# A graph layer over 206,250 edges: the gather's waits, the place of the messages and the array rows of the first layer are changed

**Profile.** The page is one execution under the profiler, slowest core; times in us unless marked ns, Lnnn a source line. Parts: engine busy times, 40 slices in busy tenths (PEclk is TensorE's granted clock), DMA queues, the critical chain, the costliest instruction groups (busy, mean ns, idle before and its releaser), DMA issues.

```text
span 2211.8 us, 38948 instructions
## 1 busy us (share of the span) xinstructions
PE 2167.1 (98%) x12104; PEld 1913.3 (87%) x12104; DVE 2096.0 (95%) x4152; ACT 1593.5 (72%) x3112; POOL 1679.6 (76%) x1679
## 2 busy tenths in 40 slices
PE   4999999999999999999999999999999999999997
PEld 4888888888888888888888888888888888888886
DVE  7899999999999999999999999999999999999997
ACT  7577777777777777777777777777777777777774
POOL 6777777777777777777777777777777777777774
PEclk9999999999999999999999999999999999999999
DMA  9554455545554555455545555455545554545552
GB/s 315 162 159 148 152 159 157 157 149 156 163 158 151 153 164 159 152 154 159 157 151 153 160 157 153 151 158 161 154 151 160 159 154 152 158 153 161 155 160 72
DMA packets 136360, 349.31 MB, mean 158 GB/s; under 512 B 32018, under 2 KB 58324, under 8 KB 136148
## 3 DMA queue, kind: packets, MB, share of 16 engines
q0 software_dynamic: 77376, 211.39, 32.2%
q1 hardware_dynamic: 58772, 135.37, 18.8%
HBM read 333.82 MB, written 12.82 MB: 157 GB/s over the span
## 4 chain that ended last, share of the span: by engine, by line
PE 93%; DVE 2%; POOL 2%; issue 1%; DMA 1%; ACT 1%; SPq 0%; DVEq 0%; ACTq 0%; POOLq 0%
PE bank L856 30%; PE bank L872 16%; PE bank L850 8%; PE bank L852 8%; PE bank L854 8%; PE bank L828 8%; PE bank L829 8%; PE bank L903 2%; PE bank L889 2%; POOL x_sba L374 1%; POOL hx L585 1%; DVE bank L694 1%; PE bank L879 1%; PE bank L896 1%; DVE mhl L704 0%
## 5 line engine op out<-in xcount | busy, mean ns | idle before, releaser
L585 POOL DMA_INDIRECT hx<-gather_table,sidx x1612 | 1641.0, 1018 | 494.4 <-issue 465.9
L856 PE MATMUL bank<-wc,hf 128*128 128x256 f32 x3224 | 957.9, 378 | 0.0
L850 PE MATMUL bank<-wcr,hh 128*128 128x256 f32 x1612 | 706.8, 438 | 0.0
L694 DVE SCALAR_TENSOR_TENSOR bank<-bank,gt,hx 128x256 f32<-128x256 f32 x1612 | 677.1, 482 | 16.3 <-PE bank L856 12.1
L602 ACT COPY bank<-c 128x512 f32<-128x512 f32 x802 | 444.8, 587 | 184.4 <-DVE mhl L704 184.4
L704 DVE SCALAR_TENSOR_TENSOR mhl<-bank,mhl 128x512 fp32r<-128x512 f32 x806 | 517.1, 683 | 23.6 <-ACT mhl L609 19.1
L595 ACT ACTIVATE hh<-bank 128x512 fp32r<-128x512 f32 x403 | 240.9, 598 | 381.8 <-PE bank L829 379.6
L856 PEld LDWEIGHTS bank<-wc,hf 128*128 128x128 f32 x3224 | 492.0, 188 | 0.0
L609 ACT ACTIVATE mhl<-bank 128x512 fp32r<-128x512 f32 x806 | 449.8, 607 | 26.1 <-DVE bank L694 23.4
L852 PE MATMUL bank<-wcr,hh 128*128 128x256 f32 x1612 | 452.3, 281 | 0.0
L854 PE MATMUL bank<-wcr,hl 128*128 128x256 f32 x1612 | 450.4, 279 | 0.0
(11 more groups left out here) (103 smaller groups left out, 1222.8 us busy)
## 6 DMA issues: line engine op xcount, KB each, us to landing
raw<-in_attr_m SPq DMA_DIRECT2D x202, 512.0 KB
hx<-gather_table,sidx POOLq DMA_INDIRECT x1612, 2.8
x_sba<-in_x SPq DMA_DIRECT2D x12, 512.0 KB, 8.8
gather_table<-x_sba SPq DMA_DIRECT2D x12, 512.0 KB, 7.8
xt<-in_x SPq DMA_DIRECT2D x48, 128.0 KB
out<-xt SPq DMA_DIRECT2D x48, 128.0 KB
dst_i<-in_dst_m SPq DMA_DIRECT2D x1, 805.5 KB
sidx<-in_src_m SPq DMA_DIRECT2D x1, 805.5 KB
```

The costliest lines, as they stand in the source:

```text
L585: eng.indirect_dma_start(out=hx[:, u % NX, j, :], out_offset=None, in_=tables, in_offset=bass.IndirectOffsetOnAxis(ap=sidx[:, t:t + 1], ax ...
L694: last = eng.scalar_tensor_tensor(out=b, in0=b, scalar=gt[:, t:t + 1], in1=hx[:, u % NX, 2 * q + j, :], op0=ALU.mult, op1=ALU.add)
L850: eng.matmul(o, hh[:, u % 2, e0:e0 + P], wcr[:, 0, :], start=False, stop=False, skip_group_check=seeded)
L856: last = eng.matmul(o, hf[:, u % 2, e0:e0 + P], wc[:, 1, :], start=False, stop=(j == 1), skip_group_check=seeded)
```

**Starting point.**

- median of 3 runs: 2214.47 us (2211.24 to 2214.50)
- profiled execution, its own time: 2213.49 us
- its span in the trace: 2211.8 us
- PE matmul busy: 2167.1 us (98%)
- VectorE busy: 2096.0 us (95%)
- ScalarE busy: 1593.5 us (72%)
- GpSimd busy, idle before its gathers: 1641.0 us, 494.4 us
- chain that ended last, by engine: PE 93%, DVE 2%, POOL 2%
- granted TensorE clock, mean: 0.995

**Task.**

```
x: (6250, 256)   src, dst: (206250,), sorted by dst   edge_attr: (206250, 65)
h        = max(layernorm(x), 0)
polarity = clip(edge_attr[:, 0:1], 0, 1);  raw = edge_attr[:, 1:]
e        = relu(raw @ W_e1.T + b_e1) @ W_e2.T + b_e2
edge_emb = (e * (polarity + 0.01)) @ W_le.T + b_le
msg      = relu(h[src] + edge_emb)
aggr     = segment_sum(msg, dst, 6250)
t        = layernorm((h + aggr) @ W_g1.T + b_g1) * ln_g + ln_b
out      = x + relu(t) @ W_g2.T + b_g2
```

**Patch.** The first layer of a unit used K=128 rows of the array: 64 rows for the high part of the attributes and 64 for the low part and the bias, with 512 columns. Now the attributes lie in two halves of 64 rows, one for each half of the unit's edges, and each product (high x high, low weight x high, high x low) is a matmul of 64 rows and 256 columns; the two halves write different PSUM banks. The bias is given to ScalarE's activation, which now writes the whole hidden layer to SBUF (`hf`) and copies its first half to `hh`. `total` writes its sum over the gathered rows in SBUF instead of PSUM; the messages are formed from there, one unit later, with one instruction for four tiles in place of two for two tiles each. GpSimd waits only for the `hx` buffer, which is released by the low part of the message. Segment sums come two units later in the loop instead of one.

```diff
@@ gather (GpSimd) @@
-                        if u >= NX and u % NW == 0:
-                            eng.wait_ge(r_t, 2 * (u + NW - 1 - NX) + 2)
-                        if u >= LEAD:
-                            eng.wait_ge(r_l2, 2 * (u - LEAD) + 2)
+                        if u >= NX:
+                            eng.wait_ge(r_ml, u - NX + 1)
@@ split of the attributes: raw, rhi and rlo have half the columns @@
-            eng.tensor_tensor(rlo[F:P, u % NM, :], part(u)[F:P], rhi[F:P, u % NM, :].bitcast(F32),
+            eng.tensor_tensor(rlo[:, u % NM, :], part(u), rhi[:, u % NM, :].bitcast(F32),
                               ALU.subtract).then_inc(r_rl, 1)
@@ ScalarE @@
-                        eng.wait_ge(r_l1, 2 * u + 1)
-                        eng.activation(hh[:, u % 2, :], LA[0][:, :], ACT.Relu).then_inc(r_hh, 1)
-                        eng.wait_ge(r_l1, 2 * u + 2)
-                        eng.activation(hf[:, u % 2, :], LA[1][:, :], ACT.Relu).then_inc(r_hf, 1)
+                        eng.wait_ge(r_l1, u + 1)
+                        for k in range(2):
+                            eng.activation(halves(hf[:, u % 2, k, :]), feature(k), ACT.Relu, bias=b1[:, k:k + 1]).then_inc(r_hf, 1)
+                        eng.wait_ge(r_hf, 2 * u + 1)
+                        eng.copy(hh[:, u % 2, :], hf[:, u % 2, 0, :]).then_inc(r_hh, 1)
 
                     def seed(u):
-                        eng.wait_ge(r_ml, 2 * (u - 2) + 2)
                         for q in range(2):
+                            eng.wait_ge(r_t, 2 * (u - 2) + q + 1)
                             eng.copy(LB[(2 * u + q) % 4][:, :].rearrange("p (j n) -> p j n", j=2),
...
-                    def message_high(u, q):
-                        if u >= 2:
-                            eng.wait_ge(r_sg, u - 1)
-                        eng.wait_ge(r_t, 2 * u + q + 1)
-                        eng.activation(mh[:, u % 2, 2 * q:2 * q + 2, :],
-                                       LB[(2 * u + q) % 4][:, :].rearrange("p (j n) -> p j n", j=2),
-                                       ACT.Relu).then_inc(r_mh, 1)
+                    def message_high(u):
+                        if u >= 3:
+                            eng.wait_ge(r_sg, u - 2)
+                        eng.wait_ge(r_t, 2 * u + 2)
+                        eng.activation(mh[:, u % 3, :, :], hx[:, u % NX, :, :], ACT.Relu).then_inc(r_mh, 1)
@@ VectorE @@
-                        eng.scalar_tensor_tensor(out=hl[:, u % 2, :], in0=LA[0][:, :], scalar=0.0,
-                                                 in1=hh[:, u % 2, :].bitcast(F32),
-                                                 op0=ALU.max, op1=ALU.subtract).then_inc(r_hl, 1)
+                        eng.tensor_tensor(hl[:, u % 2, :], hf[:, u % 2, 0, :], hh[:, u % 2, :].bitcast(F32),
+                                          ALU.subtract).then_inc(r_hl, 1)
...
-                            last = eng.scalar_tensor_tensor(out=b, in0=b, scalar=gt[:, t:t + 1],
-                                                            in1=hx[:, u % NX, 2 * q + j, :],
+                            x = hx[:, u % NX, 2 * q + j, :]
+                            last = eng.scalar_tensor_tensor(out=x, in0=b, scalar=gt[:, t:t + 1], in1=x,
                                                             op0=ALU.mult, op1=ALU.add)
...
-                        if u >= 2:
-                            eng.wait_ge(r_sg, u - 1)
-                        for q in range(2):
-                            eng.wait_ge(r_mh, 2 * u + q + 1)
-                            eng.scalar_tensor_tensor(out=ml[:, u % 2, 2 * q:2 * q + 2, :],
-                                                     in0=LB[(2 * u + q) % 4][:, :].rearrange("p (j n) -> p j n", j=2),
-                                                     scalar=0.0,
-                                                     in1=mh[:, u % 2, 2 * q:2 * q + 2, :].bitcast(F32),
-                                                     op0=ALU.max, op1=ALU.subtract).then_inc(r_ml, 1)
+                        eng.wait_ge(r_mh, u + 1)
+                        eng.scalar_tensor_tensor(out=ml[:, u % 3, :, :], in0=hx[:, u % NX, :, :], scalar=0.0,
+                                                 in1=mh[:, u % 3, :, :].bitcast(F32),
+                                                 op0=ALU.max, op1=ALU.subtract).then_inc(r_ml, 1)
@@ order of VectorE's loop, without the node tiles @@
-                        raw_low(u + 3); onehot(u + 1); total(u, 0); total(u, 1); hidden_low(u + 2); message_low(u)
+                        hidden_low(u + 2); total(u, 0); total(u, 1); raw_low(u + 3); message_low(u - 1); onehot(u - 1)
@@ order of ScalarE's loop, without the node tiles @@
-                        hidden_high(u + 2); message_high(u, 0); message_high(u, 1); raw_high(u + 4); seed(u + 2)
+                        hidden_high(u + 2); message_high(u - 1); raw_high(u + 4); seed(u + 2)
@@ TensorE @@
+                        if u >= 1:
+                            eng.wait_ge(r_hf, 2 * u)
                         for k in range(2):
-                            if u >= 1:
-                                eng.wait_ge(r_hf if k else r_hl, u)
-                            eng.matmul(LA[k][:, :], w1r[:, 0, k * P:k * P + P], rhi[:, u % NM, :], start=True, stop=False)
-                            eng.matmul(LA[k][:, :], w1r[:, 1, k * P:k * P + P], rlo[:, u % NM, :],
-                                       start=False, stop=True).then_inc(r_l1, 1)
+                            for i, (w, r) in enumerate(((0, rhi), (1, rhi), (0, rlo))):
+                                for h in range(2):
+                                    last = eng.matmul(LA[h][:, D * k:D * k + D], w1r[F * h:F * h + F, w, k * P:k * P + P],
+                                                      r[F * h:F * h + F, u % NM, :], start=(i == 0), stop=(i == 2))
+                        last.then_inc(r_l1, 1)
...
-                        second_layer(u); first_layer(u + 2); segment(u - 1)
+                        second_layer(u); first_layer(u + 2); segment(u - 3)
```

More of the change, by code:

```diff
@@ L32 @@
 NX = 4
-NW = 1
-LEAD = 3
 NM = 4
@@ L41 @@
 ASIDE = 4
-COUNT = 12
+COUNT = 14
+BACK = 2
 OWN = 9
@@ L48, with gnn @@
 NODE_GROUPS = [(4 * g, min(4, NT - 4 * g)) for g in range((NT + 3) // 4)]
-def gnn(nc, x, src, dst, src_m, dst_m, pol_m, pol, first, attrT, attr_m, W_e1T, b_e1, b_e1r, W_e2, b_e2, W_leT, b_le,
+def gnn(nc, x, src, dst, src_m, dst_m, pol_m, pol, first, attrT, attr_m, W_e1T, b_e1, W_e2, b_e2, W_leT, b_le,
         W_g1T, b_g1, ln_g, ln_b, W_g2T, b_g2, out):
@@ L62, in sem @@
             return c.enter_context(nc.semaphore(name))
-        bank = [ctx.enter_context(nc.psum_tensor(f"bank{i}", [P, 512], F32)) for i in range(8)]
+        pair = ctx.enter_context(nc.psum_tensor("pair", [P, 2, 512], F32))
+        bank = [pair[:, 0, :], pair[:, 1, :]]
+        bank += [ctx.enter_context(nc.psum_tensor(f"bank{i}", [P, 512], F32)) for i in range(2, 8)]
         ident = sb("ident", [P, P])
@@ L97, in setup @@
             wle = sb("wle", [P, 2, D], F32, c)
-            btmp = sb("btmp", [P, D], F32, c)
-            btmr = sb("btmr", [P, D], F32R, c)
             bg1 = sb("bg1", [1, D], F32, c)
@@ L120, in setup @@
                 (w1[0:F, :], W_e1T), (w1[F:P, :], W_e1T),
-                (btmp[0:1, :], b_e1r[None, :]), (btmp[32:33, :], b_e1r[None, :]),
                 (b1[:, :], b_e1),
@@ L155, in gpsimd @@
                 eng.memset(g2r[:, :].bitcast(F32), 0.0).then_inc(s_m, 1)
-                eng.memset(w1r[:, 1, :].bitcast(F32), 0.0).then_inc(s_m, 1)
                 eng.iota(iota_i[:, :], pattern=[[1, P]], base=0, channel_multiplier=0).then_inc(s_io, 1)
@@ L159, in gpsimd @@
                 eng.wait_ge(s_z, 3)
-                eng.wait_ge(s_m, 6)
+                eng.wait_ge(s_m, 5)
                 eng.wait_ge(s_io, 2)
@@ L190, in vector @@
                 eng.wait_ge(s_w, 16 * len(loads))
[L191 to L195, removed]
+                eng.wait_ge(s_m, 5)
+                link(eng, eng.tensor_copy(w1r[:, 0, :], w1[:, :]))
                 yield
-                eng.tensor_tensor(w1r[F:P, 0, :], w1[F:P, :], w1r[F:P, 1, :].bitcast(F32), ALU.subtract)
-                eng.tensor_tensor(w1r[32:33, 1, :], btmp[32:33, :], btmr[32:33, :].bitcast(F32),
-                                  ALU.subtract).then_inc(s_wt, 1)
+                eng.tensor_tensor(w1r[:, 1, :], w1[:, :], w1r[:, 0, :].bitcast(F32), ALU.subtract).then_inc(s_wt, 1)
                 yield
@@ L401, in gnn @@
         r_load = [sem(f"r_load{i}") for i in range(NR)]
-        r_one = sem("r_one")
         r_rh = sem("r_rh")
@@ L407, in gnn @@
         early = ExitStack()
-        raw = sb("raw", [P, NR, 1024], F32, early)
-        rhi = sb("rhi", [P, NM, 512], F32R, early)
-        rlo = sb("rlo", [P, NM, 512], F32R, early)
+        raw = sb("raw", [P, NR, 512], F32, early)
+        rhi = sb("rhi", [P, NM, 256], F32R, early)
+        rlo = sb("rlo", [P, NM, 256], F32R, early)
```

(109 more changed lines are left out.)

**After the run.** Change in run time: +13.2%.

The kernel after takes 2503.96 us (median of 8 runs, 2497.62 to 2515.20) against 2213.52 us before: ratio 1.1316, 95% interval 1.1297 to 1.1335. It is slower by 290 us. The profiled execution took 2508.53 us, its span in the trace is 2506.8 us. The mean granted TensorE clock was 0.993 of full speed, 0.995 before, so the clock is not the cause.

The account below looks back on a forecast made before the run. The prediction took TensorE to bound the units, with GpSimd beside it at the same pace. From 2214 us it took some 60, about 56 of them from the first layer, to reach about 2155 us, range 2095 to 2250 us.

Parts of the forecast that it names:

- The first layer saves 0.14 us a unit: On TensorE, six first-layer pairs take 0.78 us against 0.92, saving 0.14 us in each of 403 units, about 56 us.
- rival for a slower kernel: On TensorE, pair halves don't run together: 1.40 us instead of 0.92, 0.48 us more per unit, 2410 us; chance of slower 0.24.
- The ring: On ScalarE and VectorE, a new ring of hidden layer, low part, totals and seeds, near 5 us a unit, may cost some.
- About one gather in four is stretched by a hidden wait for TensorE: On GpSimd, about one gather in four takes 1.3 to 1.5 us instead of 0.94, read as a hidden wait for TensorE.
- floor of 2095 us for GpSimd: On GpSimd, 1612 unstretched gathers need 2015 us; with about 80 us of start and end, no time below 2095 us.
- VectorE gets relief: On VectorE, sums no longer return to PSUM (4 x 0.482 us); low parts become one instruction instead of 2 x 0.683 us.

**Why the prediction was wrong.**

Forecast was 2155 us; 2504 us were measured. The main cause, about 172 of the 290 us, is that TensorE now waits on VectorE's new program order: with every fourth gather left out, so that GpSimd holds nothing up, the kernel still took 2450 us, against 2278 us with the new first layer alone. Half of that, 85 us, is shown by an edit: with the low part of the attributes formed at the head of VectorE's loop again, as before, the time fell from 2450 to 2365 us with a quarter of the gathers left out, and from 2504 to 2393 us with all of them. The other 87 us (2365 against 2278) come with the new messages and their order. By the traces 83 of them lie in the some 100 units in which TensorE transposes a window of sums or a layernormed node tile: there it waits 62 us in place of 3.5 for VectorE, which forms both behind the messages. No run moved these steps alone, so that the order is what delays them is argued and not shown.

The other parts of the 290 us: the first layer on 64 rows costs 65 us on TensorE (2278 against 2213 us with it alone), and the gathers 54 us (2504 against 2450 us). The parts were measured one on top of the other, in this order, and are not prices that add up in another order. With the low part at the head, the gathers are worth 27 us (2393 against 2365 us, by single runs 9 to 39). The new messages alone, without the new first layer, take 2303 us, paced by the gathers. So the two halves of the change cost 65 and 90 us by themselves, and some 135 us come only when both are in. With the messages alone TensorE waited 30 us for the low part of the attributes, with both 147 us. The hidden layer then reaches VectorE after 1.8 us of ScalarE's work in place of 0.6 us, which lengthens the loop of waits by an estimated 1.2 us.

Step by step:

- *The first layer saves 0.14 us a unit, since its halves run together on separate rows.* That the halves run together was right: a pair takes 0.11 to 0.12 us until the next. The term had the wrong sign: second layer, first layer and segment sums together take 5.15 in place of 4.98 us a unit, 0.17 us more instead of 0.14 less. By starts the block itself takes 0.22 us less, but it begins 0.28 us later behind the second layer and the segment sums take 0.11 us longer. The forecast put the way into and out of the split array at nothing. The forecast's rival for a slower kernel, halves that don't run together (2410 us), did not happen. The Trainium skill, page "TensorEngine Tiling (Array Packing)", section "Key Properties", says that a change of the tiling mode drains TensorE; the traces agree in that the way in and out costs more than the pairs save, 0.17 us a unit in all; no run here tells a drain from weight loads that are no longer hidden.
- *The ring (a closed loop of waits) of hidden layer, low part, totals and seeds comes near 5 us and may give some back.* This step failed worst. The forecast's sum gave it no price. There was a ring, but it ran through the low part of the attributes and the next first layer, which the forecast did not look at: behind the totals, the low part that the next first layer needs waits for the hidden layer of the unit before. With every fourth gather left out it measured about 5.5 us from hidden layer to hidden layer in a unit without a node tile, and the kernel took 5.9 us a unit in the mean ((2450 - 80) / 403, with some 80 us of start and end).
- *About one gather in four is stretched by a hidden wait for TensorE, which the change removes.* Wrong. Where GpSimd does wait for a buffer the trace shows it as idle time (847 us with a quarter of the gathers left out); in the kernel before, no gap ahead of a gather behind the first was over 0.3 us. The stretch, on one gather in five over the whole trace, is a hold: a gather with a VectorE instruction of two SBUF inputs under way 0.13 us after its start ends 0.82 us after that instruction. The change put two more instructions of this kind into each unit, and the gathers' excess, their time over 0.95 us, rose from 113 to 405 us in sum. With one operand of the low part of the hidden layer taken from PSUM, and nothing else changed but a wait and the bias left out of that part, the hold on it fell from 48.8 us to nothing and the kernel took 2451 us instead of 2504. The forecast's floor of 2095 us for GpSimd (1612 gathers of 1.25 us and 80 us) took the hold as gone; with the 113 us of the kernel before the same sum is about 2208 us, next to the 2213 measured. So by this estimate a shorter first layer had little to win as long as the hold stayed. The Trainium skill, page "SBUF — State Buffer", section "Who interferes with whom", states that a VectorE instruction with two SBUF inputs contends with a GpSimd instruction that reads SBUF; the trace agrees: of the excess in the kernel before, 0.3 us fell on totals with an operand in PSUM and 110.5 us on the two kinds of instruction with both in SBUF.
- *VectorE gets relief.* Its busy time fell from 2096 to 1911 us, but the time did not follow: VectorE then waited 498 us for the hidden layer from ScalarE, in place of 18.

**What to carry to other kernels.**

Before an instruction is moved in the order of one engine, follow what it feeds: a small operand of a later unit that is put behind a long wait ties the engine that it feeds to a ring within one unit. Time saved by packing half-height matmuls has to be set against one entry and one exit per block; six pairs did not pay for them here (5.15 against 4.98 us a unit). And when several engines are near their limit, a removed limit shows the next one close by: cut the suspect's work in a run before believing the chain, which here named GpSimd and its issue for 92% when it stood only 54 us above the next limit.

**What the runs showed of the hardware.**

- A gather of 128 rows holds GpSimd for 0.95 us, with 0.30 us of issue between two. If a VectorE instruction with both inputs in SBUF runs 0.13 us after its start, it ends 0.82 us after that instruction, or after the next one of the kind if that follows at once; this was so for four kinds of instruction. With one input in PSUM it ends on time: 177 and 178 gathers began under a low part of the hidden layer that read PSUM, and none was held.
- How much such holds cost is a matter of phase: low part of the attributes, low part of the message and one-hot matrix held the gathers for 352 us in the kernel after (272.8 + 40.9 + 37.9) and for about 200 us in the kernel with the new messages and the old first layer.
- Six pairs of matmuls on 64 rows each, between matmuls on 128 rows, cost 0.17 us a unit more than the four matmuls on 128 rows that they replaced (5.15 against 4.98 us for second layer, first layer and segment sums), though a pair inside the block takes 0.11 to 0.12 us.
- Totals that write 128x256 values to SBUF in place of PSUM took 476 ns instead of 482.
